# Six tanh slots instead of four, one buffer of normalised rows, and five instead of six row fills per expert, in a cross-attention and expert kernel

**Trace summary.** One profiled execution on the slowest core, in us unless ns is written; L12 is line 12 of the kernel. 1 busy time (PEld: TensorE's weight loads), 2 busy tenths in 40 slices (PEclk: granted clock), 3 DMA queues, 4 the chain that ended last, 5 costly groups with the idle time before them and its releaser, 6 DMA issues.

```text
span 1180.0 us, 20074 instructions
## 1 busy us (share of the span) xinstructions
PE 1071.7 (91%) x5897; PEld 849.8 (72%) x5898; DVE 671.3 (57%) x1381; ACT 580.2 (49%) x931; POOL 107.7 (9%) x222
## 2 busy tenths in 40 slices
PE   6998989998866089999999999999999999999995
PEld 4674546564521068888889998889999999988994
DVE  6953616661571455666565447776445544576964
ACT  3487797769788243433433333443333233244441
POOL 1000002220224200010001001001000100010101
PEclk9999999999968579999999999999999999999998
DMA  9740001110122433244234224434222522253430
GB/s 302 296 165 1 37 0 72 72 72 0 73 86 81 167 127 108 73 140 148 80 109 152 71 71 137 154 119 157 71 71 71 172 77 86 92 192 107 135 124 22
DMA packets 79511, 126.50 MB, mean 107 GB/s; under 512 B 7765, under 2 KB 40661, under 8 KB 79473
## 3 DMA queue, kind: packets, MB, share of 16 engines
q1 hardware_dynamic: 69025, 100.01, 25.0%
q0 software_dynamic: 8336, 26.01, 6.0%
q10 hardware_dynamic: 2112, 0.01, 0.1%
HBM read 91.62 MB, written 37.90 MB: 110 GB/s over the span
## 4 chain that ended last, share of the span: by engine, by line
PE 57%; issue 3%; DVE 2%; DMA 2%; ACT 0%; POOL 0%; DVEq 0%; POOLq 0%; ACTq 0%; SPq 0%
PE PS L1395 29%; PE PS L1444 26%; DMA xin<-dispatched 2%; PE PS L1383 1%; DVE hh L1071 1%; DVE y_out L1114 1%; DVE xl L1091 1%; ACT relu_out L669 0%; POOL out_dram L489 0%; DVE y_out L1101 0%; DVE w2l L1062 0%; DMA dispatched<-x_all,slot_idx 0%; PE PS L1410 0%; DVE hx L1085 0%; POOL dispatched L478 0%
## 5 line engine op out<-in xcount | busy, mean ns | idle before, releaser
L669 ACT ACTIVATE relu_out<-PS,b1T 128x512 f32<-128x512 f32 (+1 forms) x256 | 137.4, 580 | 432.9 <-PE PS L1395 365.6
L574 ACT ACTIVATE h_ring<-featT,txtT 128x512 f32<-128x512 f32 x400 | 246.9, 710 | 33.6 <-PE PS L1304 33.3
L1395 PE MATMUL PS<-xh,w1h 128*128 (+2 forms) x704 | 234.9, 334 | 9.3 <-DVE xl L1091 5.4
L1395 PE MATMUL PS<-xh,w1l 128*128 (+2 forms) x704 | 234.3, 333 | 0.0
L1395 PE MATMUL PS<-xl,w1h 128*128 (+2 forms) x704 | 234.1, 332 | 0.0
L1071 DVE CAST hh<-relu_out 128x512 fp32r<-128x512 f32 x192 | 82.2, 428 | 251.8 <-ACT relu_out L669 251.8
L1444 PE MATMUL PS<-w2h,hh 128*128 128x512 f32 x506 | 203.0, 401 | 0.0
L1444 PE MATMUL PS<-w2l,hh 128*128 128x512 f32 x506 | 197.9, 391 | 0.0
L1444 PE MATMUL PS<-w2h,hl 128*128 128x512 f32 x506 | 197.6, 391 | 0.0
L1395 PEld LDWEIGHTS PS<-xh,w1h 128*128 128x128 f32 x704 | 133.6, 190 | 19.9 <-issue 12.5
L1395 PEld LDWEIGHTS PS<-xl,w1h 128*128 128x128 f32 x704 | 133.5, 190 | 6.7
(11 more groups left out here) (193 smaller groups left out, 1109.2 us busy)
## 6 DMA issues: line engine op xcount, KB each, us to landing
w1s<-in_L_ffn_w_dram SPq DMA_DIRECT2D x64, 512.0 KB, 4.3
w2s<-in_L_ffn_w_dram SPq DMA_DIRECT2D x64, 512.0 KB, 3.6
dispatched<-blank POOLq DMA_DIRECT2D x1, 10320.0 KB, 33.6
xin<-dispatched SPq DMA_DIRECT2D x7, 1290.0 KB, 7.7
x_all<-in_x_dram SPq DMA_DIRECT2D x8, 1024.0 KB, 14.0
out_dram<-x_all SPq DMA_DIRECT2D x8, 1024.0 KB, 4.8
b2wide<-in_L_ffn_b_dram SPq DMA_DIRECT2D x8, 256.0 KB, 8.1
xin<-dispatched SPq DMA_DIRECT2D x5, 258.0 KB, 3.4
```

The lines of the kernel that those rows point to most:

```text
L574: ins = act.activation(h_ring[:, t, c, :], featT[bb % 2][:, c, :], ACT.Tanh, bias=txtT[:, c, bb, col])
L669: ins = act.activation(relu_out[:, f, cols], src, ACT.Relu, bias=b1T[:, ds(j * QF + f, 1)])
L1395: ins = pe.matmul(dst, wt[k][:, c, f * P:(f + 1) * P], xt[:, ds(e % 2, 1), c, a:z].rearrange("p k n -> p (k n)"), start=(c == 0 and m == 0 ...
```

**Starting point.**

| | us |
|---|---|
| median of 3 runs | 1182.35 (1180.58 to 1183.68) |
| profiled execution: time / span | 1181.75 / 1180.0 |
| TensorE busy | 1071.7 (91%) |
| VectorE busy | 671.3 (57%) |
| ScalarE busy | 580.2 (49%) |
| GpSimd busy | 107.7 (9%) |
| mean granted TensorE clock | 0.961 of full |

**Computes.**

```python
# attention
txt  = einsum('btd,de->bte', ctx, Ws)
feat = einsum('bfd,de->bfe', layernorm(x), W)
h    = tanh(txt[:, None, :, :] + feat[:, :, None, :] + b)      # one (rows x 512) plane per key
rho  = einsum('bftd,d->bft', h, w) + (1 - qm)[:, None, :] * NEG
att  = softmax(rho); txt_h = einsum('bft,btd->bfd', att, ctx)
x    = x + tanh(txt_h . Wcw + bcw) * layernorm(x) + tanh(txt_h . Wcb + bcb)
# experts, top 1
logits = layernorm(x) @ gate_w.T + gate_b; idx = argmax(logits)
hdn  = relu(buf[e] @ w1[e] + b1[e]); y = hdn @ w2[e] + b2[e]
x    = x + y[idx, pos] * top_prob
```

**Change tried.** The ring has six slots. The first group of every batch uses slots 0 to 3, all later groups of the batch use slots 4, 5, 2, 3. The one semaphore that frees slots becomes three: for the first two keys of later groups, for the last two keys of every group, and for the first group of a batch; for a first group the count of the early keys is advanced in the tail of its batch instead. TensorE branches on whether a group is the batch's first, and ScalarE computes the slot in a register. The normalised rows have one buffer, and ScalarE makes the rows of batch bb+3 where it made those of bb+4. The fills of an expert go from the order 0, 2, 1, 3, 2, 4 to 2, 0, 3, 1, 4. VectorE waits for the blanking of the dispatch buffer once, in batch 1, and once for the first transposes; some parts of SBUF lie elsewhere.

```diff
-        h_ring = part(attention, "h_ring", [P, G, DC, S])
+        h_ring = part(attention, "h_ring", [P, G + EXTRA, DC, S])
...
-        xn = [part(attention, f"xn{k}", [P, NI, D]) for k in (0, 1)]
+        xn = part(attention, "xn", [P, NI, D])
...
-        FILLS = [s for p in range(NU // 2 - 1) for s in (p, p + 2)]
+        FILLS = [s for p in range(NU // 2 - 1) for s in (p + 2, p)][:NS]
...
             def some_keys(bb, k0, g, which):                       # ScalarE
                 for t in which:
-                    wait_apart(act, s_hfree, (k0 + g) * G + t + 1)
+                    if t < EXTRA:
+                        wait_apart(act, s_hearly, (k0 + g) * EXTRA + t + 1)
+                        later = min(g, 1) if isinstance(g, int) else (g + (PASSES - 1)) // PASSES
+                        slot = t + G * later
+                    else:
+                        wait_apart(act, s_hlate, (k0 + g) * EXTRA + t - EXTRA + 1)
+                        slot = t
...
             def keys(bb, n, k0):
...
+                if 0 < bb < B - 1:
+                    act.wait_ge(s_hfirst, bb)
...
-                if bb + 4 < B:
+                if bb + 3 < B:
                     act.wait_ge(s_tfull, (bb + 3) * DC)
-                    normalise(bb + 4)
+                    normalise(bb + 3)
...
             act.wait_ge(s_ffree, DC * B)
+            act.wait_ge(s_hfirst, B - 1)
             some_keys(B - 1, k0, 0, range(G // 2))
...
-            def key_products(kk):                                  # TensorE
+            def key_products(kk, first):
                 wait_apart(pe, s_rfree, kk + 1)
                 for t in range(G):
+                    slot = t if first or t >= EXTRA else t + G
                     wait_apart(pe, s_h, kk * G + t + 1)
...
-                    ins.then_inc(s_hfree, 1)
+                    if t >= EXTRA:
+                        ins.then_inc(s_hlate, 1)
+                    elif not first:
+                        ins.then_inc(s_hearly, 1)
+                    elif t == EXTRA - 1:
+                        ins.then_inc(s_hfirst, 1)
...
                 with pe.Fori(0, n) as g:
-                    key_products(k0 + g)
+                    with pe.If(g < 1):
+                        key_products(k0 + g, True)
+                    with pe.Else():
+                        key_products(k0 + g, False)
...
                 for c2 in range(1, DC):
                     ins = project_chunk(c2)
+                    if c2 == 1:
+                        ins.then_inc(s_hearly, EXTRA)
...
-                    up(e, j + 1, 1, n, b)
+                    done = base + (7 * p + 2) // 4
+                    up(e, j + 1, 1, n, done)
...
-                        with pe.If(p < NU // 2 - 1):
+                        with pe.If(p < NU // 2 - 1 - m):
                             fill(b + m, m, j + 2)
```

More of the change, by code:

```diff
@@ L39, in xattn_moe_kernel @@
     APART = 2
-    assert NG > APART
+    EXTRA = 2
+    PASSES = 32
+    assert NG > APART and NG <= PASSES and APART == 2 and G == 2 * EXTRA
     assert DC * COL == P and G <= COL
@@ L143, in xattn_moe_kernel @@
         gw_rows = part(prelude, "gw_rows", [E, D])
+        part(prelude, "apart_from_ring", [P, 504])
         gate_sel = part(prelude, "gate_sel", [P, 2, P])
@@ L147, in xattn_moe_kernel @@
         prelude.close()
-        h_ring = part(attention, "h_ring", [P, G, DC, S])
+        h_ring = part(attention, "h_ring", [P, G + EXTRA, DC, S])
         rho_rows = part(attention, "rho_rows", [P, S])
-        featT1 = part(attention, "featT1", [P, DC, S])
         z = part(attention, "z", [P, NI, T])
         pw = part(attention, "pw", [P, 2, NI, T])
-        part(attention, "apart_from_prelude", [P, 1496])
+        featT1 = part(attention, "featT1", [P, DC, S])
         logit_rows = part(attention, "logit_rows", [P, S])
@@ L231, in xattn_moe_kernel @@
         s_h = sem("tanh_ready")
-        s_hfree = sem("rho_key_done")
+        s_hearly = sem("first_two_keys_of_a_group_done")
+        s_hlate = sem("last_two_keys_of_a_group_done")
+        s_hfirst = sem("first_group_of_a_batch_done")
         s_rfree = sem("bankR_read")
@@ L293, in hidden_col @@
             return s * P if tiles < NS or s < TA else AW + (s - TA) * P
-        FILLS = [s for p in range(NU // 2 - 1) for s in (p, p + 2)]
-        assert sorted(set(FILLS)) == list(range(NS))
+        FILLS = [s for p in range(NU // 2 - 1) for s in (p + 2, p)][:NS]
+        assert sorted(FILLS) == list(range(NS)) and NS == NU // 2 + 1
         PRE_FILLS = B + 2 + 2 * DC
@@ L515, in normalise @@
                 for i in range(NI):
-                    ins = act.activation(xn[n % 2][:, i, :], x_all[:, n, i, 0:D], ACT.Identity,
+                    ins = act.activation(xn[:, i, :], x_all[:, n, i, 0:D], ACT.Identity,
                                          bias=shift_x[:, n, i:i + 1], scale=rstd_x.bitcast(fp32)[:, n, i:i + 1])
@@ L569, in some_keys @@
                 for t in which:
-                    wait_apart(act, s_hfree, (k0 + g) * G + t + 1)
+                    if t < EXTRA:
[5 more added lines that the diff above has]
+                        slot = t
+                    slot = slice(slot, slot + 1) if isinstance(slot, int) else ds(slot, 1)
                     for c in range(DC):
@@ L573, in some_keys @@
                         col = slice(at, at + 1) if isinstance(at, int) else ds(at, 1)
-                        ins = act.activation(h_ring[:, t, c, :], featT[bb % 2][:, c, :], ACT.Tanh,
+                        ins = act.activation(h_ring[:, slot, c, :].rearrange("p k s -> p (k s)"), featT[bb % 2][:, c, :], ACT.Tanh,
                                              bias=txtT[:, c, bb, col])
@@ L610, in _ @@
                     act.wait_ge(s_lnx, 4)
-                    normalise(3)
                     act.wait_ge(s_ldl, 5 * 16)
@@ L696, in expert @@
                     if not last:
-                        x_high(fill, e + 1, p, 0)
+                        x_high(fill, e + 1, p + 2, 0)
                     w2_high(j, 0, n)
                     if not last:
-                        x_high(fill + 1, e + 1, p + 2, 1)
+                        x_high(fill + 1, e + 1, p, 1)
                     w1_high(j + 2, 0, n + 1)
@@ L705, in expert @@
                 n = (e + 1) * (NU // 2) - 1
-                fill = NS + (e + 1) * len(FILLS) - 2
+                fill = NS + (e + 1) * len(FILLS) - 1
                 w1_high(j + 1, 1, n)
@@ L709, in expert @@
                 if not last:
-                    x_high(fill, e + 1, NU // 2 - 2, 0)
+                    x_high(fill, e + 1, NU // 2, 0)
                 w2_high(j, 0, n)
                 if not last:
-                    x_high(fill + 1, e + 1, NU // 2, 1)
                     w1_high(j + 2, 0, n + 1)
@@ L742, in _ @@
             dve.sem_inc(s_rfree, 1)
-            dve.sem_inc(s_hfree, G)
+            dve.sem_inc(s_hearly, 2 * EXTRA)
+            dve.sem_inc(s_hlate, EXTRA)
             dve.sem_inc(s_yr, 1)
@@ L827, in normalise @@
                 for i in range(NI):
-                    ins = dve.tensor_scalar(xn[n % 2][:, i, :], x_all[:, n, i, 0:D],
+                    ins = dve.tensor_scalar(xn[:, i, :], x_all[:, n, i, 0:D],
                                             mean_x[:, n, i:i + 1], rstd_x.bitcast(fp32)[:, n, i:i + 1],
@@ L878, in _ @@
             moments(pre, [1])
+            dve.wait_ge(s_tfull, DC)
             normalise(1)
@@ L906, in rows_of_group @@
             def rows_of_group(kk):
-                dve.wait_ge(s_hfree, kk * G + 2 * G)
+                dve.wait_ge(s_hlate, kk * EXTRA + 2 * EXTRA)
                 dve.wait_ge(s_row, kk + 1)
@@ L1001, in _ @@
                 end = score_rows(*key_groups(bb))
+                if bb == 1:
+                    dve.wait_ge(s_blank, 16)
                 if 1 <= bb:
@@ L1125, in pair @@
                     if not last:
-                        x_rows(fill, e + 1, p, 0)
-                        x_rows(fill, e + 1, p + 2, 1)
+                        x_rows(fill, e + 1, p + 2, 0)
+                        if not tail:
+                            x_rows(fill, e + 1, p, 1)
                     hidden(j, 0)
                     if not last:
-                        x_low(fill, e + 1, p, 0)
+                        x_low(fill, e + 1, p + 2, 0)
                     w2_low(j, 0)
-                    if not last:
-                        x_low(fill + 1, e + 1, p + 2, 1)
+                    if not (last or tail):
+                        x_low(fill + 1, e + 1, p, 1)
                     if not (last and tail):
@@ L1143, in expert @@
                     pair(e * NU + 2 * p + 2, NS + e * len(FILLS) + 2 * p, p, False)
-                pair(e * NU + NU - 2, NS + (e + 1) * len(FILLS) - 2, NU // 2 - 2, True)
+                pair(e * NU + NU - 2, NS + (e + 1) * len(FILLS) - 1, NU // 2 - 2, True)
                 residual(e)
@@ L1176, in transposed @@
                     for i in range(NI):
```

(21 more changed lines are left out.)

**Outcome.** Faster: a run takes 1.3% less time than it did.

| | before | after |
|---|---|---|
| median, us | 1182.46 (4 runs, 1180.58 to 1183.68) | 1167.24 (4 runs, 1166.01 to 1167.43) |
| ratio | | 0.9869, 95% interval 0.9854 to 0.9885 |
| profiled execution: time / span, us | 1181.75 / 1180.0 | 1167.12 / 1165.3 |
| first product of the expert stage, us of the span | 421.07 | 412.00 |

The kernel is 15.2 us faster. The spans differ by 14.7 us; the expert stage begins 9.1 us earlier and takes 5.6 us less (1180.0 - 421.07 = 758.9 against 1165.3 - 412.00 = 753.3).

What follows compares the result with a forecast made beforehand. ScalarE and TensorE take turns in attention, with stalls between batches; TensorE never rests in the experts. Gains of 13.5 - 0.9 + 4.2 + 1 - 2 = 15.8 us gave 1166.5 us, range 1159 to 1176.

Steps and rivals of the forecast that it cites:

- What binds between batches: Attention stage, between batches: ScalarE fills four slots in 9.91 us of TensorE's 13.6 us tail, then idles 5.00 us.
- The credit of 3.1 us a batch, 13.5 us in all: Batches 1 to 5: two early keys save 4.95 us less 1.8; four places at 3.1 us, one at 1.1.
- TensorE's own pace: In the batch with two groups, TensorE's 7.5 us a group plus the tail leaves only about 1.1 us to gain.
- The wait one key later between the last two batches, 0.9 us lost: Between the last two batches the wait comes one key later, costing about 0.9 us.
- Normalised rows in one buffer cost nothing: ScalarE's normalising pass of 2.92 us moves to one batch later, ends well before TensorE's transposes, costs nothing.
- The way to the slower side: Normalising pass lands on TensorE's tail in five batches (14.6 us), branches eat the run-ahead: about 1193 us; slower 0.06.
- Branches and register work, 2 us: Attention stage: the added branch per key group and register arithmetic may cost 2 us.
- Experts, 4.2 + 1 us: Expert stage: 28 fewer transposes at 0.15 us save 4.2 us; 1 of 5.4 us waiting for split rows credited.
- the sum of 15.8 us: Whole kernel: total predicted gain, 13.5 - 0.9 + 4.2 + 1 - 2 = 15.8 us.

**Why the prediction was right on the time, and where steps of it were off.**

A batch's keys are worked off in groups of four: ScalarE writes a key's tanh plane into a slot of the ring, TensorE multiplies it. The main cause of the outcome: ScalarE's tanh pass may run six keys ahead of TensorE instead of four while TensorE does a batch's tail (projection, gate logits, transposes). With everything else of the change kept and the lead put back to four keys the kernel took 1178.5 us, against 1167.2 with the change and 1182.5 before, and batches 1 to 5 took 226.9 us, against 217.8 with the change and 227.8 before. The remaining part is the sixth fill that is left out of every next expert (of its five slot tiles one was normalised, transposed and split twice); with that alone the kernel took 1177.3 us.

**What binds between batches: right.** The prediction held that ScalarE fills its slots in 9.9 us during a tail of 13.6 us and then stands for 5.0 us, and that two more keys move work into that stall. Put back to a lead of four keys, the stall was 4.93 us again; with six slots one piece of 14.8 us stands in its place. The Trainium skill, Perfetto Trace Analysis, section Identifying Performance Opportunities (under Optimization Strategy), says that the same gap repeating on the engine that should be saturated can mean that buffers are too few. The trace agrees: ScalarE's gap of 5.0 to 5.3 us stood at four of the batch borders, and with two more slots 1.4 to 2.3 us were left of it.

**The credit of 3.1 us a batch, 13.5 us in all: this is the step that failed most.** The prediction took 1.8 us off the 4.95 us of two keys, because the third key of the second group still needs a slot that TensorE frees only at its third key. That part held: ScalarE's wait before the second group shrank by 2.8 to 3.9 us in these five batches (from 8.75 to 5.71, 5.27 to 1.42, 5.00 to 2.25, 4.97 to 1.63 and 4.99 to 1.60 us). But the prediction followed the ring no further. The first key of the third group needs slot 4, which the second group has just filled, and waits for TensorE's first product of that group: 0.71 to 0.96 us in each of the four batches with three or more groups. The five batches together gained 10.0 us (227.8 to 217.8), not 13.5: about 2.2 in each of the four and 1.3 in the one with two groups, where 1.1 was forecast. When the early slots alternated from group to group, so that this wait could not arise, the five batches took 214.0 us, 3.8 less, and the kernel 1163.0 us; the batch with two groups, where this wait cannot arise, stayed at 28.4 us. That is the missing 3.5 us. TensorE's own pace is thus not what had eaten it.

**The wait one key later between the last two batches, 0.9 us lost: wrong.** The wait was forecast and came: ScalarE stood for 6.45 us there, before the change for 4.37. But it cost nothing. TensorE's products of the third key of the last batch began 14.29 us after batch 6's first key products before (321.83 to 336.12) and after (312.26 to 326.55), and those of the last key 57.33 us after them in both. From batch 6's first key products to the start of the last fold of batch 7 (the product that TensorE makes when a group is copied out) the time did go from 59.5 to 60.2 us, but that lies in the last key's eight products alone: 1.04 us before, at a granted clock of 1.00, and 1.79 us after, at 0.57. So the 0.7 us are TensorE's clock, not the wait.

**Normalised rows in one buffer cost nothing: right.** Alone in the kernel before, this took 1181.1 us (ratio 0.9982, 0.9970 to 0.9994), if anything a little less, and the pass ended 12 us before its transposes. The way to the slower side, in which this pass of 2.92 us lands on TensorE's tail, is ruled out.

**Branches and register work, 2 us: too much.** A group in which TensorE waits for nothing lasts 7.3 us before and after (94.07 to 101.36 and 94.47 to 101.75). With the lead of four keys and all the rest of the change the kernel was 1.2 us above the one with five fills alone, with overlapping intervals. Batches 1 to 5, with 18 key groups, took 226.9 us in that kernel and 226.8 us in the one with five fills alone. In the profiled execution the first key products come 0.4 us later than before (74.37 against 73.96), but with five fills alone, without a branch, they came at 74.55. So the bill is between 0 and 1.2 us.

**Experts, 4.2 + 1 us: right, slightly low.** The stage is 5.6 us shorter in the trace. TensorE does all but never rest there (busy 721.28 of 730 us from 420 to 1150 us before), so what is taken from it counts. From one expert's last products to the next one's, five experts gained 0.4 to 0.8 us each, in line with the four transposes (forecast at 0.6); the two experts with the shortest periods (76.5 and 73.9 us) gained 1.3 and 1.6, as one wait of 0.8 to 0.9 us for split rows went with the sixth fill in each: 1.6 us where 1 was credited. A likely reason, which no run here tests, is that each half of a "down" (the second product) is short in these two and covers less of the split that the next "up" (the first product) waits for.

In all, that the sum of 15.8 us met the 15.2 us is partly luck: 3.5 us too much for the run-ahead stood against 2 us for branches that hardly show, 0.9 us for a wait that cost nothing, and 0.4 us too little for the experts. The 14.7 us between the two traces are made up so: 10.0 in batches 1 to 5 and 5.6 in the experts, less 0.4 for the later start and 0.7 for the clock in the last key, and 0.2 less time between the last fold and the experts.

**What to carry to other kernels.**

When slots are added to a ring, follow every reuse of a slot until the two engines are in step again: the first stall shrinks, and the next reuse may have one of its own. Giving the new slots only to some positions leaves the old ones as the limit; letting the early slots take turns from group to group was worth another 4 us here with the same memory. Compare stages batch by batch from the same event on the engine that both kernels share, and look at the clock of each stretch before a single batch's gain is explained.

**What the runs showed of the hardware that was not expected.**

TensorE's granted clock falls within the attention stage although the engine is busy most of the time. It was, before, 0.83 over 120 to 130 us (7.86 of 10 us busy), 0.74 over 166 to 172 us (6.00 of 6 us busy), and 0.97 to 1.00 in the neighbouring stretches; 1.00 is the level of 2.4 GHz, and values between are a stretch partly at 1.2 GHz. In each place TensorE had been waiting for tanh planes several times in a row, 0.7 to 1.4 us each. But the same waits do not always bring a fall: in batch 5 before they came in the same way (281 to 305 us) and the clock was 1.00 over 280 to 305 us. What decides it stays open.

What such a fall costs depends on where it lands. On the last group of a batch, which the next batch waits for, the projection and the fold came 1.4 to 1.5 us later: from the last key's products to the fold (the product with the group's copied scores) 5.3 us (125.00 to 130.28 us) with the clock down, 3.9 us (175.41 to 179.28 us) with it up. TensorE's timeline before:

```profile
125.00 1.89 PE L1304 MATMUL PS<-h_ring,wsel 128*4 128x512 f32 x8 [1.41 <-ACT h_ring L574]
...
130.28 0.95 PE L1290 MATMUL PS<-fold,rho_rows 128*128 128x4 f32 x8
...
175.41 1.04 PE L1304 MATMUL PS<-h_ring,wsel 128*4 128x512 f32 x8 [0.74 <-ACT h_ring L574]
...
179.28 0.95 PE L1290 MATMUL PS<-fold,rho_rows 128*128 128x4 f32 x8
```

On a middle group it cost nothing: batch 1 took 50.4 us with the fall on its last group (the kernel before), but 48.9 and 49.1 us with it on its third (five fills alone, and six slots with a lead of four keys); batch 2 took 49.3 us with the fall on its third group (the kernel before) and 49.3 and 49.4 us with none (the same two). So single batches can differ by some 1.5 us between kernels by the place of such a fall alone.
